# Second layer norm of a two-layer local-attention block: feature-major with matmul statistics, or token-major with a transfer and bn_stats

## The diff under test

The residual `xa` gets a third half row per token (`xa3`). SyncE copies the upper half rows one partition down inside SBUF: one transfer for tile 0, two for tile 1. Reading halves 0 and 2 then gives the shifted row. VectorE takes `bn_stats` and `bn_aggr` of it, GpSimd raises to -1/2 as before, VectorE normalises with one `tensor_scalar` per tile, PE turns the result and ACT copies it to `h_n`. The matmuls `mean`, `variance`, `spread_inv`, the VectorE operations `centre` and `diagonal`, and the ACT operation `squares` are gone. In the order of the step, PE's `turn_h` moves from before `turn_qk(a, 3)` to behind `turn_p(a, 1)`, ACT's `copy_h` behind `exps(a, 3)`, and VectorE's `variances` from before `maxima(a, 3)` to behind it. The order of GpSimd's step stays. Stores are issued between the two shifts of a later item.

```diff
+            def shift_rows(i, tile):
+                dst, src = xa3[i % 2][:, tile, 2, :], xa3[i % 2][:, tile, 1, :]
+                sp.wait_ge(s["xa_ready"], 2 * i + tile + 1)
+                sp.dma_start(dst[1:128, :], src[0:127, :]).then_inc(s[f"shifted{tile}"], 16)
+                if tile:
+                    sp.dma_start(dst[0:1, :], xa3[i % 2][127:128, 0, 1, :]).then_inc(s["shifted1"], 16)
...
+            for i in range(LAYERS * B):
+                shift_rows(i, 0)
+                if i > B:
+                    store(i - 1 - B)
+                shift_rows(i, 1)
+            store(B - 1)
...
             def turn_h(n):
                 l, sl = spot(n)
-                pe.wait_ge(s["xa_ready"], count(2, n, 2))
+                pe.wait_ge(s["ht_ready"], count(1, n, 1))
                 for tile in range(2):
-                    ins = pe.transpose(bank[7][:, 128 * tile:128 * tile + 128], xa[sl][:, tile, :], ident[:, :])
+                    ins = pe.transpose(bank[7][:, 128 * tile:128 * tile + 128], h_tok[:, tile, :], ident[:, :])
                 ins.then_inc(s["h_turned"], 1)
-            def mean(n):
...
-            def variance(n):
...
-            def spread_inv(n):
...
# PE step
-                if f:
-                    turn_h(f)
                 if a:
                     turn_qk(a, 3)
                     turn_p(a, 0)
-                if f:
-                    mean(f)
                 if p:
                     turn_x(p)
                 if a:
                     scores(a, 2)
                 if p:
                     project(p, 0)
-                if f:
-                    variance(f)
                 if a:
                     scores(a, 3)
...
                     weigh_v(a, 0)
                     turn_p(a, 1)
                 if f:
-                    spread_inv(f)
+                    turn_h(f)
                 if p:
                     project(p, 2)
# ACT
             def copy_h(n):
                 ac.wait_ge(s["h_turned"], count(1, n, 1))
-                shifted(h_fm, bank[7]).then_inc(s["h_out"], 1)
+                ac.activation(h_n[:, :], bank[7][:, 0:T], ACT.Copy).then_inc(s["hn_ready"], 1)
# DVE
-            def centre(n):
...
+            def row_stats(n, tile):
+                l, sl = spot(n)
+                ve.wait_ge(s[f"shifted{tile}"], count(16 * (tile + 1), n, 16 * (tile + 1)))
+                ve.bn_stats(h_stat[:, tile, :], xa3[sl][:, tile, 0::2, :]).then_inc(s["stat_done"], 1)
             def variances(n):
-                ve.wait_ge(s["var_done"], count(1, n, 1))
-                ve.tensor_scalar(h_var[:, :], bank[7][:, 0:2], LN_EPS, None, ADD).then_inc(s["var_ready"], 1)
...
+                for tile in range(2):
+                    ins = ve.bn_aggr(h_mv[:, tile, :], h_stat[:, tile, :])
+                ins.then_inc(s["mv_done"], 1)
+                ve.wait_ge(s["mv_done"], count(1, n, 1))
+                ve.tensor_scalar(h_var[:, :], h_mv[:, :, 1], LN_EPS, None, ADD).then_inc(s["var_ready"], 1)
+            def scale_h(n):
+                l, sl = spot(n)
                 ve.wait_ge(s["hinv_ready"], count(1, n, 1))
                 for tile in range(2):
-                    ins = ve.tensor_scalar(diag[:, tile, :], ident[:, :], h_inv[:, tile:tile + 1], None, MUL)
-                ins.then_inc(s["diag_ready"], 1)
...
+                    ins = ve.tensor_scalar(h_tok[:, tile, :].rearrange("p (s d) -> p s d", s=2), xa3[sl][:, tile, 0::2, :],
+                                           h_mv[:, tile, 0:1], h_inv[:, tile:tile + 1], SUB, MUL)
+                ins.then_inc(s["ht_ready"], 1)
# DVE step
                 if f:
-                    centre(f)
+                    row_stats(f, 0)
                 if a:
                     copy_p(a, 0)
                     inv_sums(a, 1)
                     maxima(a, 2)
                 if f:
+                    row_stats(f, 1)
+                    ve.wait_ge(s["stat_done"], count(2, f, 2))
+                if a:
+                    maxima(a, 3)
+                if f:
                     variances(f)
                 if a:
-                    maxima(a, 3)
-                if f:
-                    diagonal(f)
-                if a:
                     inv_sums(a, 2)
+                if f:
+                    scale_h(f)
+                if a:
                     copy_p(a, 1)
-                if f:
-                    scale_h(f)
```

More of the change, by code:

```diff
@@ L131, in build @@
         b1 = sb("b1", [128, LAYERS, 6])
-        mean_h = sb("mean_h", [128, 128])
-        ones = sb("ones", [128, 128])
         xs = [sb(f"xs{i}", [128, 2, H]) for i in range(2)]
-        xa = [sb(f"xa{i}", [128, 2, H]) for i in range(2)]
+        xa3 = [sb(f"xa3{i}", [128, 2, 3, H // 2]) for i in range(2)]
+        xa = [a[:, :, 0:2, :].rearrange("p t s d -> p t (s d)") for a in xa3]
         fm = sb("fm", [H, T + 2])
-        h_fm = sb("h_fm", [H, T + 2])
+        h_tok = sb("h_tok", [128, 2, H])
+        h_stat = sb("h_stat", [128, 2, 6])
+        h_mv = sb("h_mv", [128, 2, 2])
         qb = [sb(f"qb{i}", [128, NWIN, 4, 2, WIN]) for i in range(2)]
@@ L143, in build @@
         h_inv = sb("h_inv", [128, 2])
-        diag = sb("diag", [128, 2, 128])
         nmx = [sb(f"nmx{i}", [128, 4]) for i in range(2)]
@@ L183, in build @@
         ot = sb("ot", [128, 4, 128])
-        h_cen = sb("h_cen", [H, T])
-        h_sq = sb("h_sq", [H, T])
         h_n = sb("h_n", [H, T])
@@ L229, in build @@
           kt_out window_started score_ready max_ready exp_done rr_ready pn_ready p_turned p_out pv_done
-          o_out wo_done xa_ready h_turned h_out mu_done hc_ready hsq_ready var_done diag_ready hn_ready
+          o_out wo_done xa_ready shifted0 shifted1 stat_done mv_done ht_ready h_turned hn_ready
           w1_done gelu_done hh_ready w2_done x_ready pre_ready fin_step ymean_ready ysq_ready yvar_ready
-          yinv_ready y_ready var_ready hinv_ready bc_done
+          yinv_ready y_ready var_ready hinv_ready
         """.split()
@@ L326, in _, with store @@
                          ).then_inc(s["end_loaded"], 16)
[L327 to L331, removed]
+            def shift_rows(i, tile):
[4 more added lines that the diff above has]
+                    sp.dma_start(dst[0:1, :], xa3[i % 2][127:128, 0, 1, :]).then_inc(s["shifted1"], 16)
+            def store(i):
+                sp.wait_ge(s["y_ready"], i + 1)
+                sp.dma_start(out[i, :, :].rearrange("(h p) d -> p h d", p=128),
+                             y_tiles[:, i, :, :]).then_inc(s["stored"], 16)
+            sp.wait_ge(s["f_zeroed"], 1)
+            for i in range(LAYERS * B):
[4 more added lines that the diff above has]
+            store(B - 1)
             sp.wait_ge(s["stored"], 16 * B)
@@ L346, in _ @@
             po.memset(fm[:, :], 0.0)
-            po.memset(h_fm[:, :], 0.0)
-            po.memset(mean_h[:, :], 1.0 / H)
-            po.memset(ones[:, :], 1.0)
+            for i in range(2):
+                po.memset(xa3[i][0:1, 0, 2, :], 0.0)
             po.memset(hh[:, :, :], 1.0).then_inc(s["f_zeroed"], 1)
@@ L821, in ffn_up @@
                     pe.wait_ge(s["hn_ready"], count(1, n, 1))
+                if k == 1:
+                    pe.wait_ge(s["x_ready"], count(1, n, 1))
                 if k == 2:
@@ L1079, in copy_q @@
                 ins.then_inc(s["qt_out"], 1)
-            def squares(n):
-                ac.wait_ge(s["hc_ready"], count(1, n, 1))
-                ac.activation(h_sq[:, :], h_cen[:, :], ACT.Square).then_inc(s["hsq_ready"], 1)
             def last_sq(n):
@@ L1120, in step @@
                     copy_q(a, 1)
-                if f:
-                    copy_h(f)
                 if a:
@@ L1126, in step @@
                     copy_x(p)
-                if f:
-                    squares(f)
                 if p:
@@ L1136, in step @@
                     exps(a, 3)
+                if f:
+                    copy_h(f)
                 if p:
@@ L1447, in add_attention @@
                                  ).then_inc(s["xa_ready"], 1)
-            def centre(n):
+            def row_stats(n, tile):
                 l, sl = spot(n)
-                ve.wait_ge(s["mu_done"], count(1, n, 1))
-                ve.tensor_tensor(h_cen[:, :], h_fm[:, 0:T], bank[5][:, 0:T], SUB).then_inc(s["hc_ready"], 1)
+                ve.wait_ge(s[f"shifted{tile}"], count(16 * (tile + 1), n, 16 * (tile + 1)))
+                ve.bn_stats(h_stat[:, tile, :], xa3[sl][:, tile, 0::2, :]).then_inc(s["stat_done"], 1)
             def variances(n):
-                ve.wait_ge(s["var_done"], count(1, n, 1))
-                ve.tensor_scalar(h_var[:, :], bank[7][:, 0:2], LN_EPS, None, ADD).then_inc(s["var_ready"], 1)
-            def diagonal(n):
+                for tile in range(2):
[5 more added lines that the diff above has]
+                l, sl = spot(n)
                 ve.wait_ge(s["hinv_ready"], count(1, n, 1))
                 for tile in range(2):
```

(16 more changed lines are left out.)

## The computation

```python
def _layer(x, ...):
    h = shift_token(x)                  # upper 64 features come from the token before
    q, k, v = split(h @ wqkv)           # 8 heads of 64, l2norm, rotary, windows of 64 tokens
    x = x + local_attention(q, k, v) @ wo
    h = shift_token(x)
    mu = h.mean(-1, keepdims=True)
    var = h.var(-1, keepdims=True)
    h = (h - mu) / jnp.sqrt(var + 1e-05) * lg + lb
    a, g = jnp.split(h @ w1 + b1, 2, axis=-1)
    x = x + (a * gelu(g)) @ w2 + b2
# behind layer 2: a residual add and a layer norm without scale or shift, then the store
```

## The kernel as it stood

| | before |
|---|---|
| median of 3 runs | 607.33 us (606.35 to 607.46) |
| span of the profiled execution | 604.4 us |
| time of the fastest run beside it | 606.35 us |
| PE busy | 509.3 us (84%), 4008 matmuls |
| DVE busy | 416.0 us (69%), 820 instructions |
| ACT busy | 390.6 us (65%), 1157 instructions |
| POOL busy | 360.3 us (60%), 363 instructions |
| chain that ended last | PE 39%, ACT 17%, issue 15%, DVE 14%, POOL 12% |

### Profiler output for the unedited kernel

One profiled execution on the slowest core, in us unless ns is written; L12 is line 12 of the kernel. 1 busy time (PEld: TensorE's weight loads), 2 busy tenths in 40 slices (PEclk: granted clock), 3 DMA queues, 4 the chain that ended last, 5 costly groups with the idle time before them and its releaser, 6 DMA issues.

```text
span 604.4 us, 11945 instructions
## 1 busy us (share of the span) xinstructions
PE 509.3 (84%) x4008; PEld 379.4 (63%) x4008; DVE 416.0 (69%) x820; ACT 390.6 (65%) x1157; POOL 360.3 (60%) x363
## 2 busy tenths in 40 slices
PE   4986797635779999999999999997989898989864
PEld 2475675213557777767777777776767666767743
DVE  2865545557587686968778696878778696959532
ACT  2932112544778687787868878787878778787621
POOL 4344333338477595857759595776858494949310
PEclk9755656757999999999999999999999999999886
DMA  8400000000000000000000000000000000000000
GB/s 296 154 2 1 2 0 1 1 0 1 1 1 2 2 2 0 0 0 0 0 0 0 2 1 2 2 1 10 2 9 0 9 0 9 0 9 0 10 10 9
DMA packets 5616, 8.24 MB, mean 14 GB/s; under 512 B 848, under 2 KB 3792, under 8 KB 5456
## 3 DMA queue, kind: packets, MB, share of 16 engines
q1 hardware_dynamic: 5584, 7.83, 3.6%
HBM read 6.78 MB, written 1.05 MB: 13 GB/s over the span
## 4 chain that ended last, share of the span: by engine, by line
PE 39%; ACT 17%; issue 15%; DVE 14%; POOL 12%; DMA 1%; DVEq 0%; POOLq 0%; SPq 0%; ACTq 0%; PEldq 0%
PE bank L708 6%; DVE rot L1423 4%; POOL rot_s L428 4%; PE bank L741 4%; ACT pm L1063 4%; PE bank L718 4%; POOL rn L434 3%; PE bank L745 3%; PE bank L758 3%; PE bank L774 3%; ACT qb L1077 2%; POOL pm L443 2%; PE bank L836 2%; DVE rot L1415 2%; ACT L1097 1%
## 5 line engine op out<-in xcount | busy, mean ns | idle before, releaser
L428 POOL TENSOR_TENSOR rot_s<-qk,sin_t 128x256 f32<-128x256 f32 x128 | 116.1, 934 | 4.9 <-ACT qk L1050 2.8
L443 POOL TENSOR_TENSOR pm<-pm,rr 128x256 f32<-128x256 f32 (+1 forms) x64 | 67.3, 1051 | 65.4 <-DVE rr L1437 64.6
L708 PE MATMUL bank<-wqkv,fm 128*128 128x512 f32 x192 | 103.3, 624 | 3.0 <-ACT qk L1050 1.2
L434 POOL TENSOR_TENSOR rn<-ss,minus_half 128x16 f32<-128x16 f32 x32 | 99.7, 3115 | 4.9 <-DVE ss L1400 4.1
L1063 ACT ACTIVATE pm<-bank,nmx 128x128 f32<-128x128 f32 (+1 forms) x256 | 87.2, 356 | 8.0 <-DVE nmx L1433 5.3
L718 PE MATMUL bank<-ident,rot 128*128 128x128 f32 x256 | 41.6, 287 | 34.4 <-ACT qb L1077 19.2
L1433 DVE TENSOR_REDUCE nmx<-bank 128x4 f32<-128x256 f32 (+1 forms) x64 | 39.8, 623 | 41.5 <-PE bank L741 20.7
L774 PEld LDWEIGHTS bank<-pt,vt 128*64 128x64 f32 (+1 forms) x1024 | 35.0, 136 | 42.1 <-DVE pt L1441 28.6
L1049 ACT ACTIVATE qk_sq<-bank 128x512 f32<-128x512 f32 x64 | 38.6, 603 | 34.1 <-PE bank L708 33.5
L718 PEld LDWEIGHTS bank<-ident,rot 128*128 128x128 f32 x256 | 28.9, 144 | 43.5 <-issue 23.1
L1063 ACT ACTIVATION_READ_ACCUMULATOR pm<-bank,nmx 128x1 f32 x256 | 53.2, 208 | 0.0
(11 more groups left out here) (223 smaller groups left out, 1131.3 us busy)
## 6 DMA issues: line engine op xcount, KB each, us to landing
wqkv<-in_wqkv SPq DMA_DIRECT2D x1, 1536.0 KB, 8.0
x_fm<-in_x_fm SPq DMA_DIRECT2D x4, 256.0 KB, 5.0
out_x<-x_tok SPq DMA_DIRECT2D x8, 128.0 KB, 1.8
w<-in_w SPq DMA_DIRECT2D x1, 682.0 KB, 5.5
wo_sb<-in_wo SPq DMA_DIRECT2D x1, 512.0 KB, 8.8
w<-in_w SPq DMA_DIRECT2D x1, 384.0 KB, 9.4
tabs<-in_c_tabs SPq DMA_DIRECT2D x1, 256.0 KB, 5.0
wo_bd<-in_wo_bd SPq DMA_DIRECT2D x1, 256.0 KB, 9.5
```

The costliest lines, as they stand in the source:

```text
L428: ins = po.tensor_tensor(rot_s[tile][:, kind, :, to], qk[tile][:, kind, :, fro], sin_t[:, l, tile, kind, to].unsqueeze(1).to_broadcast([12 ...
L434: po.tensor_tensor(rn[tile][:, :], ss[tile][:, :], minus_half[:, :], POW).then_inc(s["rn_ready"], 1)
L443: po.tensor_tensor(p, p, rr[w % 2][:, :].unsqueeze(2).to_broadcast([128, 4, keys(w).stop]), MUL).then_inc(s["pn_ready"], 1)
L708: pe.matmul(proj_bank(n, k)[:, :], fm[:, 128 * tile:128 * tile + 128], wqkv[:, l, INNER * kind:INNER * kind + INNER], start=True, stop=Tru ...
```

## On the chip

The edit cost 3.5% of the run time.

The changed kernel takes 628.83 us (median of 4 runs, 622.99 to 632.81), the kernel before 606.84 us. The ratio of the other runs is 1.035, with a 95% interval of 1.029 to 1.041: slower by about 21 us. The runs of the changed kernel spread over 10 us, those of the kernel before over 4 us, and the longer a run of the changed kernel, the lower its mean granted clock (0.888 at 622.99 us, 0.878, 0.876 and 0.871 at 632.81 us). The profiled execution took 622.99 us, span 621.2 us.

A forecast was written before the change was run, and what follows sets the result against it. PE, then GpSimd, was taken to set the step, with GpSimd closing layer 2: plus 6 us there, layer 1 roughly cancelling, about 1 us saved in the drain; 612.5 us predicted, range 602 to 619.

The forecast's parts named there:

- first mechanism: In layer 2, h_var starts 1.4 us later behind window 3's maxima, and GpSimd's in-order work is held back with it.
- the loss in layer 1: In layer 1, the delay from late h_var, which the forecast took to roughly cancel against 0.77 us gained on PE.
- GpSimd closes the step of layer 2: In layer 2, the 28.1 us step closes through GpSimd; late h_var costs about 0.85 us in some seven steps, plus 6 us.
- GpSimd's slack: Idle time on GpSimd that absorbs late h_var: 0.44 plus about 0.1 us in layer 2, about 1 us more in layer 1.
- 0.77 us gained on TensorE: In PE's stretch before window 3's scores, removing mean (0.43 us) and variance (0.34 us) was claimed to save 0.77 us.
- the loss in layer 2: In layer 2, about 0.85 us in each of some seven steps from late h_var, plus 6 us in all.
- `turn_h`, waiting for VectorE in TensorE's order: In layer 1, turn_h now waits for VectorE mid-order on PE; named beside the rough cancellation, without a size of its own.
- The transfers land in time: In steady state, the shift transfers land well before their readers, judged by the 1.8 us of the stores.
- The drain saves 1 us: At the end of the kernel, the drain of the last item was claimed to save about 1 us.

## Afterwards

### Why the prediction was right in direction and wrong in size

The forecast was slower, 612.5 us with a range to 619; measured were 628.83 us. Direction and first mechanism were right, the size was short by 16 us. Two terms that the forecast had put at nothing are missing: the loss in layer 1, and the fall of TensorE's clock.

**The main cause** of the loss is the new place of `h_var` on VectorE, together with a fall of TensorE's clock that the removal of the norm's matmuls let in. With `h_var` moved back before the maxima of window 3 and nothing else, the changed kernel took 617.3 us instead of 627.8 (its median without the longest run). With unread matmuls put into TensorE's waits and nothing else, it took 617.2 us. With both it took 609.9 us, beside 607.6 us for the kernel before. So each cause costs 7 us where the other is gone and 10.5 us where it is there: in part they are one loss. The late `h_var` put alone into the kernel before made that one 16 us slower (624.0 us); there VectorE also came to wait 0.81 us for `h_inv` in each step.

- *GpSimd closes the step of layer 2, and a late `h_var` sets it back by about 0.85 us a step.* Right in kind. At full clock (with the unread matmuls) the five full steps of layer 2 took 28.9 us instead of 28.4, so 0.5 us each, 2.5 us in all where 6 had been forecast.
- *In layer 1, GpSimd's slack and 0.77 us gained on TensorE cancel the loss.* This step failed. The steps of layer 1 grew from 26.6 to 27.4 us, 6.4 us over eight of them, where nothing had been forecast. Two sizes were wrong. The first is GpSimd's slack: the forecast gave it 1 us more in layer 1 than in layer 2, but before the change GpSimd waited there 0.44 us ahead of `pm` and 0.50 us ahead of `rn`, and after it not at all. Its stretch from `h_inv` to the end of the second `rn` shortened by 0.93 us, no more. The second is TensorE's gain: the 0.43 us of `mean` had lain in a wait for VectorE's `copy_k`, which stayed (0.44 us idle before `turn_x`, the transpose of the next item), and only the 0.34 us of `variance` came through. The forecast had subtracted the matmuls' durations from the chain without asking what would end the wait in their place. So `h_var`, counted from `turn_x`, came 1.7 us later (5.36 us behind it instead of 3.64), where 1.4 us had been forecast, and 1.7 less 0.93 is the 0.8 us by which the step grew.
- *Nothing was said of the clock.* This was the larger omission: with the unread matmuls, which left the steps at full clock as they were, the kernel took 10.6 us less. That 617.2 us lies inside the forecast range, but partly by luck: the loss in layer 2 was put too high and that in layer 1 too low. `turn_h` and `mean` had cost nothing where they stood, between TensorE's waits, but they had kept it busy there. Without them it idled 1.00, 1.38 and 0.44 us in that place, the granted clock fell to its lower level, 1.2 GHz, and the next 16 matmuls took 3.5 us instead of 1.9. The step then took 32.1 us, where it took 28.8 us with the unread matmuls and 28.5 us in the kernel before. The four runs of the changed kernel were the longer the lower their mean granted clock (0.888 to 0.871), which fits more such steps in the longer ones; only one of them was traced. The Trainium skill, page "TensorE: Matmul & The Clock Gate", Part 1, says that the lower clock is the default and that activity lifts it; the trace agrees with the two levels (16 matmuls in 1.89 and in 3.51 us), and that added matmuls kept the clock at 1.00 agrees too.
- *`turn_h`, waiting for VectorE in TensorE's order, was counted among the losses of layer 1.* It waits 0.9 us in each step, but with `scale_h`, `turn_h` and `copy_h` moved behind the next attention work that wait was nearly gone and the steps of layer 1 stayed at 27.3 us (631.3 us in all). A visible wait on the busiest engine was not what ended the step.
- *Of VectorE's normalising operations the forecast said nothing.* The two `h_tok` operations take 1.42 us, although one takes 0.33 us at best: `h_inv` releases them at the moment when GpSimd goes on with its rotary products (two, 1.41 us). The Trainium skill, page "SBUF — State Buffer", section "Who interferes with whom", says that VectorE's `tensor_scalar` in its two-port mode and GpSimd share a pair of ports and shut each other out. The trace agrees in kind: the last of the two ends 0.08 us after GpSimd's. No row shows the mode, and with `h_var` early the two still took 1.30 us: no run took this effect away, so its share is open.
- *The transfers land in time.* Right while the pipeline is full: of 32 `bn_stats` only one waited. It is that of the last item, where `xa` was ready at 600.85 us and the second `bn_stats` started at 604.44, twice the 1.8 us of a store. DVE in the changed kernel:

```profile
600.56 0.29 DVE L1427 TENSOR_TENSOR xa<-xs,bank 128x128 f32<-128x128 f32 x1 [0.91 <-PE bank L798]
600.76 0.29 DVE L1434 BATCH_NORM_STATS2 h_stat<-xa 128x6 f32<-128x128 f32 x1
604.44 0.29 DVE L1434 BATCH_NORM_STATS2 h_stat<-xa 128x6 f32<-128x128 f32 x1 [3.39 <-DMA xa<-xa]
```

- *The drain saves 1 us.* It did not: the stretch up to the last `h_inv` grew by 2.5 us and that behind it shrank by 1.7.

What is left between 609.9 and 607.6 us, about 0.5%, was not taken apart. It lies mainly in layer 1, where the steps with both remedies took 26.9 us in the mean instead of 26.6.

### What to carry to other kernels

Before a small operation is moved on an in-order engine, ask which engine waits for its result and what stands in that engine's order behind it: 0.17 us of `h_var`, put behind one wait, cost 7 to 16 us, by what else stood there. A matmul taken out is worth only what the next wait on its engine does not swallow, so look at what else the following instruction waits for. And a matmul that sits free in a gap may be holding the clock up: compare the granted clock by stretches of some microseconds, and try filler matmuls before looking for the loss elsewhere.

### What the runs showed of the hardware that was not expected

- The granted clock fell without any long idle time of TensorE: the longest wait ahead of the fall was 1.38 us, in a stretch of 6 us with 3.3 us busy. It was at its lower level for most of the following 8 us (0.57 in the mean of that stretch), though TensorE was busy for 7.89 us of them, with the same matmuls taking nearly twice as long (16 of them 3.51 us instead of 1.89).
- The fall is not tied to a step: the changed kernel had it in layer 2 alone in its profiled run; with `h_var` early it came in layer 1 too. The kernel before with late `h_var` had TensorE idle for 43 of 410 us, where the kernel before had 30 of 399, and yet kept 1.00 up to 544 us; its matmuls in the gaps were still there. Such matmuls do not rule the fall out: with the unread ones and `h_var` early one step in the middle of layer 2 still had a mean of 0.94.
- `bn_stats` over 128 x 128 fp32, read as two half rows with a gap, took 0.28 us and `bn_aggr` 0.16 us.
- A shift by one partition inside SBUF (127 rows of 256 bytes, and one row in a second transfer) took 3.6 us from the end of its input to the start of its reader, in the one place where the reader waited for it.
